# Order of turns, routing and last additions in an attention and mixture-of-experts kernel, with a rearranged prologue

**Trace summary.** How to read it: one execution, slowest core, us unless ns; L and a number is a source line. 1 busy time by engine, 2 the same in 40 slices (tenths; PEclk the granted TensorE clock), 3 DMA queues, 4 the chain that set the end, 5 groups by cost and what they waited for, 6 DMA issues and landing times.

```text
span 1142.2 us, 29597 instructions
## 1 busy us (share of the span) xinstructions
PE 1084.7 (95%) x9116; PEld 943.5 (83%) x9116; DVE 775.0 (68%) x3498; ACT 866.3 (76%) x3118; POOL 590.2 (52%) x560
## 2 busy tenths in 40 slices
PE   6889979998999999999999999999999999999994
PEld 4778868877888888888888888888888888888883
DVE  5765666578677676776776776766767767767762
ACT  2676756677778878878888788788788887887883
POOL 2312217875546776667675555554554455554522
PEclk9999989999999999999999999999999999999997
DMA  9575313311112222222222222422212222222213
GB/s 242 176 224 158 107 47 99 107 25 28 26 22 38 39 39 36 35 27 41 36 37 39 43 29 43 110 40 39 41 24 36 39 41 36 41 29 32 38 18 92
DMA packets 91630, 68.53 MB, mean 60 GB/s; under 512 B 17811, under 2 KB 85037, under 8 KB 91350
## 3 DMA queue, kind: packets, MB, share of 16 engines
q0 software_dynamic: 37936, 23.24, 16.4%
q1 hardware_dynamic: 45222, 39.21, 11.4%
q10 hardware_dynamic: 8320, 4.19, 1.4%
HBM read 39.97 MB, written 34.88 MB: 66 GB/s over the span
## 4 chain that ended last, share of the span: by engine, by line
PE 78%; DVE 7%; ACT 7%; issue 3%; DMA 3%; SPq 1%; DVEq 0%; POOL 0%; ACTq 0%; POOLq 0%
PE p_o L922 13%; PE p_acc L936 8%; PE p_sa L867 7%; PE p_h L758 6%; ACT probs L664 5%; PE p_v L758 4%; PE p_v L760 4%; PE p_v L759 4%; PE p_h L760 4%; PE p_h L759 4%; PE p_sk L872 4%; PE p_qk L993 3%; PE p_sb L867 2%; PE p_qk L758 2%; PE p_qk L759 2%
## 5 line engine op out<-in xcount | busy, mean ns | idle before, releaser
L664 ACT ACTIVATE probs<-masked_s,neg_max 128x256 f32<-128x256 f32 (+1 forms) x1024 | 450.9, 447 | 4.7 <-DVE neg_max L1228 4.5
L566 POOL DMA_INDIRECT sum_dram<-yu,slots x144 | 230.1, 1598 | 243.6 <-DMA sum_dram<-yu,slots 115.4
L1257 DVE TENSOR_TENSOR hgl<-p_h,h 128x256 f32<-128x256 f32 x208 | 88.1, 424 | 203.6 <-ACT h L684 200.9
L553 POOL DMA_INDIRECT xu<-xn_dram,slots x144 | 146.7, 1018 | 114.9 <-PE p_o L978 73.8
L684 ACT ACTIVATE h<-p_h 128x256 f32<-128x256 f32 x208 | 77.9, 375 | 165.3 <-PE p_h L760 165.3
L664 ACT ACTIVATION_READ_ACCUMULATOR probs<-masked_s,neg_max 128x1 f32 x1024 | 197.7, 193 | 0.0
L922 PE MATMUL p_o<-probs,vs 128*64 128x256 f32 (+1 forms) x2048 | 194.7, 332 | 2.6 <-ACT aT L696 1.8
L922 PEld LDWEIGHTS p_o<-probs,vs 128*64 128x64 f32 x2048 | 127.2, 136 | 56.2 <-issue 3.4
L872 PE MATMUL p_sk<-qk 64*128 64x128 f32 x1024 | 168.5, 285 | 0.0
L542 POOL DMA_INDIRECT slots_dram<-pairs,slot_row x128 | 126.7, 989 | 60.6 <-issue 37.2
L872 PEld LDWEIGHTS p_sk<-qk 64*128 64x128 f32 x1024 | 142.4, 187 | 5.0
(11 more groups left out here) (195 smaller groups left out, 2703.4 us busy)
## 6 DMA issues: line engine op xcount, KB each, us to landing
xnT_dram<-xnT SPq DMA_DIRECT2D x32, 256.0 KB, 2.6
xT<-xnT_dram SPq DMA_DIRECT2D x30, 256.0 KB
xg<-in_L_attn_source SPq DMA_DIRECT2D x16, 256.0 KB, 3.2
xs<-in_L_attn_source ACTq DMA_DIRECT2D x8, 512.0 KB, 6.2
xn_dram<-xg SPq DMA_DIRECT2D x16, 256.0 KB, 3.5
sum_dram<-yout POOLq DMA_DIRECT2D x31, 128.0 KB
xu<-xn_dram,slots POOLq DMA_INDIRECT x144
sum_dram<-yu,slots POOLq DMA_INDIRECT x144
```

Source lines behind the costliest of these rows:

```text
L553: pool.indirect_dma_start(out=xu[:, u.r % 2, i, :], out_offset=None, in_=xn_dram[:, :], in_offset=bass.IndirectOffsetOnAxis(ap=slots[:, t, ...
L566: pool.indirect_dma_start(out=sum_dram[:, :], out_offset=bass.IndirectOffsetOnAxis(ap=slots[:, 2 * u.r + i, 0:1].bitcast(U32), axis=0), in ...
L664: ins = act.activation(probs[:, k % 2, x, hh, cols], masked_s[:, x, hh, cols], ACT.Exp, bias=neg_max[:, x, hh, kt:kt + 1], scale=-1.0, acc ...
```

**Old kernel.**

- time, median of 3: 1144.99 us (1143.06 to 1145.67)
- the profiled execution: 1144.17 us, span 1142.2 us
- PE busy: 1084.7 us (95%)
- DVE, ACT, POOL busy: 775.0, 866.3, 590.2 us
- PE busy 0 to 31 us, 31 to 48 us: 22.16 and 13.45 us
- PE busy 48 to 130 us, 130 to 200 us, 200 to 260 us: 75.86, 58.02 and 55.02 us
- PE busy 1110 to 1142.2 us: 16.61 us
- granted clock of PE 150 to 160 us: 0.66 of full speed

**Computes.**

```python
# source 32 x 256 x 128, 16 heads of 64, 8 experts, top 2, one shared expert, all float32
xn = layernorm(x)
q, k, v = xn @ Wq + bq, xn @ Wk + bk, xn @ Wv + bv            # per head
scores = q @ k.T / 8 + causal mask
attn = softmax(scores, axis=2)                                # over the queries
attn_out = concat(attn @ v) @ Wc + bc

gate = softmax(xn @ gate_w.T)
idx = top_k(gate + gate_b, 2)
h = (xn @ w1[e].T + b1[e]) * (xn @ w3[e].T + b3[e])           # 256 wide, g and l interleaved
a = min(g, 7) * sigmoid(1.702 * g) * (clip(l, -7, 7) + 1)
routed = sum over the two experts of gate[e] * (a @ w2[e].T + b2[e])
shared = the same with sw1, sb1, sw3, sb3, sw2, sb2
return x + attn_out + routed + shared
```

**Patch.**

- Tables: groups 4 to 15 are turned at other steps, so that no gate of a group falls into a step that is a multiple of 4; experts' weights are turned at other steps, w2 at 11 and 24; the second half's routing runs one step later.
- Prologue: query and key weights are loaded ahead of the biases; the first group is turned and the first projection made before the shared expert's weights are turned, which now happens within step 0; the later loads for the statistics are issued by SyncE in place of ScalarE. The value weights get two banks of their own.
- The second group is turned in `p_acc`, the bank of the output projections; the others still in `p_h`. VectorE splits a group one place later in a step.
- End: the last but one sequence is no longer added to `sum_dram` but kept, and added to what is read back of two sequences; from step 120 on routed tiles get their bias at the beginning of VectorE's step, and are added a step earlier from step 124 on, after the sequence of that step.

```diff
@@ -46,23 +46,28 @@
...
-    if k == DS * (end - 1) + 2:
-        return end - 2
     return k // DS - 2 if k % DS == 0 and 0 <= k // DS - 2 < end - 2 else None
+
+
+def duo_added_at(k, end):
+
+    u = Duo(k - 3 if k >= DS * (END_R - 1) + 4 else k - 4, end)
+    return u if u.routed else None
...
     for k in range(DS * end + 3):
-        if Duo(k - 4, end).routed:
-            for i in range(2):
-                of_tile[Duo(k - 4, end).r, i] = n
-                n += 1
         b = seq_added_at(k, end)
...
             n += 1
+        u = duo_added_at(k, end)
+        if u is not None:
+            for i in range(2):
+                of_tile[u.r, i] = n
+                n += 1
     return of_tile, of_seq, n
@@ -167,7 +172,7 @@
...
         xT = [sb(f"xT{par}", [P, 2, L], F32R) for par in range(2)]
-        last_sum = sb("last_sum", [P, KT, P])
+        last_sum = sb("last_sum", [P, 2, KT, P])
         yout = [sb(f"yout{par}", [P, KT, P]) for par in range(2)]
...
@@ -288,12 +293,13 @@
...
         last_based = sem("last_based")
-
-        group_turns = (0, 1, 2, 3, 5, 6, 7, 9, 10, 11, 14, 15, 17, 18, 19)
-        w13_turns = (4, 8, 12, 16, 20, 22, 23, 24)
-        w2_turns = (26, 27)
-        max_at, softmax_at, first_at, second_at = (9, 21), (10, 22), (11, 23), (12, 24)
-        count_at, place_at, place_first_at, place_second_at = (13, 25), (13, 25), (14, 26), (15, 27)
+        last_but_one = sem("last_but_one")
+
+        group_turns = (0, 1, 2, 4, 5, 6, 8, 9, 10, 14, 16, 17, 18, 20, 21)
+        w13_turns = (3, 6, 7, 15, 19, 22, 23, 27)
+        w2_turns = (11, 24)
+        max_at, softmax_at, first_at, second_at = (9, 22), (10, 23), (11, 24), (12, 25)
+        count_at, place_at, place_first_at, place_second_at = (13, 26), (13, 26), (14, 27), (15, 28)
...
@@ -353,7 +359,10 @@
...
-        qkv_banks = [(p_qk, p_v), (p_o, p_acc), (p_qk, p_v)]
+        qkv_banks = [(p_qk, p_v), (p_o, p_acc), (p_sa, p_sb)]
+
+        def bank_of_group(g):
+            return p_sk if g == 0 else p_acc if g == 1 else p_h
...
@@ -364,35 +373,41 @@
...
+            def load_qkv(i, w):
+                sp.dma_start(raw[:, i, :].rearrange("p (h k) -> p h k", h=H), w.rearrange("h d k -> d h k")).then_inc(raw_qkv_in[i], 16)
+
+            load_qkv(0, Wq)
+            load_qkv(1, Wk)
             raw13 = bias13_raw
...
                 sp.dma_start(raw13[w * NE + E:w * NE + NE, :], shared.rearrange("(a f) -> a f", a=1)).then_inc(bias13_in, 16)
-            for i, w in enumerate((Wq, Wk, Wv)):
-                sp.dma_start(raw[:, i, :].rearrange("p (h k) -> p h k", h=H), w.rearrange("h d k -> d h k")).then_inc(raw_qkv_in[i], 16)
+            sp.dma_start(sw2_raw, sw2).then_inc(first_raw_in, 16)
+            sp.dma_start(gate_raw, gate_w).then_inc(first_raw_in, 16)
+            load_qkv(2, Wv)
...
+            sp.wait_ge(qkv_bias_hi, 1)
+            sp.wait_ge(qkv_bias_lo, 1)
+            for part in range(2):
+                sp.dma_start(wqkv[part][ROW:P, :, :].bitcast(F32), qkv_bias[1 + part][:, :].bitcast(F32)).then_inc(qkv_bias_in, 16)
+
             load_w13(E)
-            sp.dma_start(sw2_raw, sw2).then_inc(first_raw_in, 16)
-            sp.dma_start(gate_raw, gate_w).then_inc(first_raw_in, 16)
             sp.dma_start(wc[:, :, :], Wc.rearrange("(c p) n -> p c n", p=P)).then_inc(small_in, 16)
...
             load_x(1)
-
-
-            sp.wait_ge(qkv_bias_hi, 1)
-            sp.wait_ge(qkv_bias_lo, 1)
-            for part in range(2):
-                sp.dma_start(wqkv[part][ROW:P, :, :].bitcast(F32), qkv_bias[1 + part][:, :].bitcast(F32)).then_inc(qkv_bias_in, 16)
+            for g in range(XS, XS + STATS_FIRST):
+                sp.wait_ge(stats_done, g - XS + 1)
+                sp.dma_start(xs[:, g % XS], x_rows[g * 2 * GROUP * P:(g + 1) * 2 * GROUP * P].rearrange("(t p) d -> p t d", p=P)).then_inc(xs_in[g % XS], 16)
...
@@ -424,7 +439,7 @@
...
-            sp.wait_ge(weights_ready, 2)
+            sp.wait_ge(weights_ready, 3)
             load_w13(0)
...
@@ -474,11 +489,13 @@
...
             sp.wait_ge(added, 16 * adds)
-            sp.dma_start(last_sum[:, :, :], sum_dram[END_R * L:TOKENS].rearrange("(t p) d -> p t d", p=P)).then_inc(last_in, 16)
-            copy_out(TOKENS // HALVES, END_R * L)
-            sp.wait_ge(y_ready, B)
-            sp.dma_start(out_rows[END_R * L:TOKENS].rearrange("(t p) d -> p t d", p=P), yout[(B - 1) % 2][:, :, :]).then_inc(out_stored, 16)
-            sp.wait_ge(out_stored, 48)
+            sp.dma_start(last_sum[:, :, :, :].rearrange("p s t d -> p (s t) d"),
+                         sum_dram[(B - 2) * L:TOKENS].rearrange("(n p) d -> p n d", p=P)).then_inc(last_in, 16)
+            copy_out(TOKENS // HALVES, (B - 2) * L)
+            for b, done in ((B - 2, last_but_one), (B - 1, y_ready)):
+                sp.wait_ge(done, B if b == B - 1 else 1)
+                sp.dma_start(out_rows[b * L:(b + 1) * L].rearrange("(t p) d -> p t d", p=P), yout[b % 2][:, :, :]).then_inc(out_stored, 16)
+            sp.wait_ge(out_stored, 64)
...
@@ -522,12 +539,11 @@
...
-            fix_w13(E)
             pool.wait_ge(first_raw_in, 32)
...
             pool.memset(gate_raw[:, ROW:P], 0.0).then_inc(gate_fixed, 1)
-            fix_w13(0)
+            fix_w13(E)
...
@@ -577,17 +593,19 @@
...
                 e = at(w13_turns, k + 1)
-                if e:
+                if e is not None:
                     fix_w13(e)
+                if seq_added_at(k, B) is not None and k >= DS * END_R:
+                    add_seq(seq_added_at(k, B))
                 for i in range(2):
...
                         scatter_slots(1, k, 0, min(1, scatters_at(1, k)))
-                    if duo(k - 4).routed:
-                        add_tile(duo(k - 4), i)
+                    if duo_added_at(k, B):
+                        add_tile(duo_added_at(k, B), i)
                 scatter_slots(1, k, 1, scatters_at(1, k))
-                if seq_added_at(k, B) is not None:
+                if seq_added_at(k, B) is not None and k < DS * END_R:
                     add_seq(seq_added_at(k, B))
...
@@ -621,21 +639,18 @@
...
-            for g in range(XS + STATS_FIRST):
+            for g in range(XS):
                 load_stats(g)
...
-            for i in range(3):
+            def split_qkv(i):
                 act.wait_ge(qkv_turned, i + 1)
...
                 ins.then_inc(qkv_hi, 1)
-            split_w13(E, p_sa)
-            halve_w2(E, 1, p_h, 1)
-            act.activation(gateT[:, 0, :], p_h[:, P:P + E], ACT.Copy).then_inc(gate_hi, 1)
             def split_xnT(g):
-                bank = p_h if g else p_sk
+                bank = bank_of_group(g)
                 act.wait_ge(xnT_done, g + 1)
...
@@ -739,14 +754,18 @@
...
+            split_qkv(0)
+            split_qkv(1)
             split_xnT(0)
-
             act.wait_ge(xnT_hi, 1)
...
                 act.activation(xT[par][:, 0, :], xnT[0][:, 0, par * L:(par + 1) * L].bitcast(F32), ACT.Copy).then_inc(first_xT, 1)
-            act.wait_ge(small_in, 16 * SMALL)
+            halve_w2(E, 1, p_h, 1)
+            act.activation(gateT[:, 0, :], p_h[:, P:P + E], ACT.Copy).then_inc(gate_hi, 1)
+            split_qkv(2)
             qk_evac(0, 0)
             qk_evac(0, 1)
+            split_w13(E, p_o)
             for k in range(LAST + 2):
...
@@ -784,26 +803,22 @@
...
             idle_turns(6)
-            for i in range(3):
+            def turn_qkv(i):
                 pe.wait_ge(raw_qkv_in[i], 16)
-                if i == 2:
-                    idle_turns(5)
-                    pe.wait_ge(qkv_lo, 1)
                 for k, bank in enumerate(qkv_banks[i]):
...
                 ins.then_inc(qkv_turned, 1)
-            idle_turns(4)
-            turn_w13(E, p_sa)
-            pe.wait_ge(first_raw_in, 32)
-            pe.wait_ge(gate_fixed, 1)
-            pe.transpose(p_h[:, 0:P], sw2_raw, ident[:, :])
-            pe.transpose(p_h[:, P:P + E], gate_raw, ident[0:E, 0:E]).then_inc(w2T_done, 1)
-
+
+            def turn_first():
+                pe.wait_ge(first_raw_in, 32)
+                pe.wait_ge(gate_fixed, 1)
+                pe.transpose(p_h[:, 0:P], sw2_raw, ident[:, :])
+                pe.transpose(p_h[:, P:P + E], gate_raw, ident[0:E, 0:E]).then_inc(w2T_done, 1)
             def turn_xn(g, k):
-                bank = p_h if g else p_sk
+                bank = bank_of_group(g)
                 pe.wait_ge(xn_done[g > 0], max(g, 1))
-                if g:
+                if g > 1:
                     pe.wait_ge(logits_ready, g)
...
@@ -875,6 +890,8 @@
...
                     pe.wait_ge(masked, 4 * k)
+                else:
+                    pe.wait_ge(weights_ready, 3)
                 first_keys(0, 0)
...
@@ -955,6 +972,8 @@
...
                             pe.wait_ge(rt, RT_STEPS * h + RT_COUNTED)
+                if k == 0 and i == 0:
+                    pe.wait_ge(wT_lo, 1)
                 if u.shared:
...
@@ -1002,10 +1021,14 @@
...
```

(65 more changed lines are left out.)

**After the run.** The edit saved 1.2% of the run time.

The changed kernel takes 1131.11 us (median of 4, 1130.43 to 1132.79) where the kernel before takes 1145.33 us (median of 4). The ratio is 0.9881, with a 95% interval of 0.9862 to 0.9899: 14 us faster, inside the range of the prediction and 6 us above its time. The profiled execution took 1130.9 us, its span is 1129.2 us.

The account below looks back on a forecast made before the run. The prediction took TensorE to bound the middle, so time could come only from where it stands still: start, group-turn steps and end. 4 - 1 + 10 - 2 + 9 = 20 us off gave 1125 us, between 1116 and 1136 us.

Parts of the forecast that it names:

- the two gains: Steps with group turns: 10 us off, 2 us lost; finish of the kernel: 9 us off.
- a third term: Start of the kernel: first query projection 4 us earlier, 1 us lost again in step 0.
- The end: Last additions into the sum: sequence 30 leaves their chain, last tiles are added a step earlier; 9 us off.
- The tables: Steps with group turns: waits on token count and split go, 10 us off; turns beside units lose 2 us.
- The prologue: Start: first projection at about 24.5 us, not 28.68 us, 4 us off; shared expert's splits in step 0 lose 1 us.
- The rival of the prediction: Second and third group held back by SyncE's queue, turns beside units wait 3 us each: 1150 us; slower: chance 0.03.

**Why the prediction was right, and where it was not.**

The kernel gains 14.2 us of 1145.33 us (1131.11 us, ratio 0.9881, 0.9862 to 0.9899). The prediction said 1125 us with a range of 1116 to 1136 us: direction and range held, the size was 20 us where 14 us came. That it came so near is in part luck: the two gains were 0.7 and 1.1 us larger than forecast, against a third term that had the wrong sign. The main cause of what was measured is two gains of nearly equal size, the end and the tables of turns and routing, of which the new prologue, with the later split, gives about a third back. The kernel before with only the new end took 0.9926 of its time (0.9898 to 0.9953), with only the new tables 0.991 (0.9874 to 0.9946), and with both 0.9816 (0.98 to 0.9832), which is 21 us less and more than the whole change has.

**The end (forecast: 9 us).** Right in size, and in its mechanism for the larger part. The prediction had the additions into the sum in memory as a chain of about 4 us each that ends after TensorE; one fewer and the last ones a step earlier was to move the result. In the traces the last addition was through at 1132.7 us and is now at 1119.5 us. The execution ended 13.2 us after TensorE's last output projection and now ends 2.7 us after it, 10.5 us less. Of that, 6.4 us are the forecast mechanism: the last store of the result is issued 0.5 us after TensorE and no longer 6.9 us. The other 4.1 us were not in the forecast: that store took 5.9 us to land and now takes 1.8 us. The copy of the earlier rows is issued 7.1 us ahead of it in place of 2.7 us; that this is the reason was not tested by itself. TensorE's lead over the kernel before is 3.3 us at step 33, 3.8 us at step 123 and 2.5 us at its end, so 0.8 us do not arrive, and the end is worth 9.7 us from step 33 on. More than the additions' lead is not to be had: they are now through 7 us ahead of TensorE, and TensorE sets the end. The new end put alone into the kernel before measured 8.5 us less.

**The tables (forecast: 10 us off for gates and count, 2 us lost to turns beside units, net 8 us).** Right in the sum. The time is read here from ScalarE's copy of the projected queries, of which there is one in each step. Alone in the kernel before, the new tables brought the copy of the queries for step 33 from 317.54 to 308.40 us, 9.1 us, of which 7.4 us in step 13: there TensorE no longer stands 5.7 us for the sum of a gate's logits that VectorE reaches only behind its masks, and no longer runs the next projections at half its clock (0.66 between 150 and 160 us). The 4.8 us that units stood for a split are gone too. Turns waited 7.3 us for the units' products in place of 3.2 us, more than forecast, but gates, which had waited 4.1 us for the same products, no longer did. The total was 10.3 us less.

**The prologue (forecast: 4 us off, 1 us lost, net 3 us off).** This is the step that failed, and it turned into a loss of more than 4 us. Its two terms went wrong separately.

- The first projection came 1.1 us earlier, not 4 us. The prediction took the shared expert's raw weights for what held it, and took the time at which the low halves of the key weights were done, 21.04 us, as given. But the same edit puts the biases' loads behind two weight loads of 512 KB: the first takes 5.71 us to issue, they are in at 14.76 us and no longer at 6.95 us, and VectorE (6.75 us) and TensorE (6.1 us) stand for them in their fixed order. Those low halves were then done at 26.29 us. With the biases' loads alone put first again, the first projection started at 20.38 us, 8.3 us earlier than before the change and twice what the forecast had from it; the profiled span was 4.1 us shorter than that of the changed kernel and the ratio 0.9815 (0.9783 to 0.9847).
- Taking the shared expert into step 0 and what goes with it costs 5.5 us, not 1 us: from the first query copy to the one three steps later it is now 27.81 us in place of 22.31 us. 1.5 us of it is the turn and the split themselves: the second product of the unit comes 11.23 us after the first query copy in place of 9.70 us. Another 0.8 us passes between the scaled values and the split of the second group, 2.93 us in place of 2.09 us. 3.05 us is the clock: TensorE stands for 3.7 and 1.3 us in step 1, its granted clock falls to 0.50, and it stays there to about 53 us. The stretch from the gate in step 1 to the last of these copies took 9.61 us with that clock in its first two thirds and 6.56 us at 1.0 throughout, in a kernel where idle matmuls kept TensorE busy ahead of it (they were too long by about 3 us themselves, so that kernel as a whole was no faster). The kernel before had a slow stretch as well, 0.50 from 42 to 44 us, but there the gate still waited for VectorE behind it, and the stretch that follows took 6.48 us at 1.0. The new bank of the second group has a part in this: turned in the old bank, the same steps took 26.25 us, and the ratio was 0.9847 (0.9825 to 0.987), which overlaps that of the changed kernel, so that a gain in the total is not shown.

**The later split (not in the forecast).** VectorE splits a group behind one more part of the masks. In step 16 the gate then waits 1.74 us in place of 1.06 us, the clock falls to 0.50 behind it, and the query copies on both sides of that step are 11.81 us apart; with the split alone put back they are 9.48 us apart, and the span is 1.9 us shorter. Four kernels with the later split took 11.75 to 11.81 us there, three with the early one and the new tables 9.48 to 9.52 us.

The terms as the traces have them: 9.1 us from the tables, 9.7 us from the end and 1.15 us from the start come off. 5.5 us in steps 0 to 2 come back, and 1.5 us between there and step 33: the later split costs 2.3 us in step 16, and the other steps together give 0.8 us back, although step 30 alone gives 1.3 us, where the clock fell with the tables alone and did not in the changed kernel. That makes 13.0 us of span (1142.2 to 1129.2 us). The rival of the prediction, that turns beside a unit wait 3 us each, did not come: all of those waits together are 5.0 us in four.

The granted clock is 0.50 or 1.00 in the stretches of these traces, and a value between them (0.62, 0.76, 0.89) stands only at the edge of a slow stretch. The Trainium skill states in "TensorE: Matmul & The Clock Gate", Part 1, that the gate that follows TensorE's activity has two settings, half of the pulses or all of them, 1.2 or 2.4 GHz; the traces agree.

**What to carry to other kernels.**

When loads are put into another order, look at who waits for the small ones that fall behind: an engine with a fixed order stands for them with all that comes after. A wait of TensorE costs more than its own length when the clock falls behind it, so two waits brought into the same step are to be priced with the slower work after them. Whether it falls can differ between two kernels with the same wait at the same place, so a gain of 1 to 2 us in one step of one profile is to be looked up in several kernels. And a change of several parts is worth taking apart even when it wins: here two parts together are faster than all of it.

**What the runs showed of the hardware.**

- A load of 4 KB took 5.71 us to issue on SyncE's queue behind two loads of 512 KB each, and loads issued after it landed at 14.76 us. Issued ahead of them, as before the change, the same load took 0.39 us to issue, and the biases were in at 6.95 us. In the Trainium skill, "Trainium Kernel Development and Optimization", Key Constraints, all issuing engines' DMAs are said to run on the same 16 DMA engines, and issuing from several to save only issue time. Here it is that issue time that counts, and no run tried another engine for the small loads.
- The granted clock did not follow from the length of a wait alone: at one place in step 30, a wait of 2.07 us was followed by 1.00 in the changed kernel and by 0.50 with the second group turned in its old bank, and the step took 10.35 and 11.96 us.
- The last store of 128 KB took 5.9 us to land before, behind a copy of 1920 KB within memory that was issued 2.7 us ahead of it. After the change a copy of 1792 KB was issued 7.1 us ahead of the last store, which landed in 1.8 us (the first number of the last row). With only the new end, a copy of 1792 KB was issued 4.1 us ahead of it, and it landed in 4.2 us. In all three the copy landed first, 0.8 to 1.9 us ahead of the store; no run left the copy out, so that it holds the store is not shown. The rows are of the DMA issues before and of those that write `out` after:

```profile
out<-sum_dram SPq DMA_DIRECT2D x1, 1920.0 KB, 7.9
...
out<-yout SPq DMA_DIRECT2D x1, 128.0 KB, 5.9
```

```profile
L434 SPq DMA_DIRECT2D out<-sum_dram x2: 507/515/523, 717.8 to 1119.9; - x2
L497 SPq DMA_DIRECT2D out<-yout x2: 378/388/397, 1122.8 to 1127.0; - x2
...
DMA to landing us min/median/max: 1.8/6.2/9.6
```
